# Splitting each Laplacian row's vector work around the low halves, and reordering the handover to the experts

## What was changed

`laplacian(b, n)` is split. `laplacian_terms` has the horizontal sum, its edge columns and the reaction product; `laplacian_sums` has the three scaled additions that end in `du`. In the four places where a row of batch b - 2 is worked off during the projections of batch b, the low halves of two mixed tiles now stand between the two parts, where they stood behind the whole row. In the last batch's attention the row is still done in one piece. The last batch gets slot columns of its own, so its slots are written without a wait for the scatter of the batch before it. Two of VectorE's weight low halves move behind `s_issued`, which GpSimd raises once the last scatter is issued. The first expert's rows are loaded in four strided parts, each with a semaphore, and transposed part by part instead of column block by column block.

```diff
--- before.py
+++ after.py
@@ -135,7 +135,7 @@
         cnt = sb("cnt", [P, E])
         base = sb("base", [P, E])
         trash = sb("trash", [P, KT])
-        slot_i = sb("slot_i", [P, KT], I32)
+        slot_i = sb("slot_i", [P, 2, KT], I32)
         b1_sb = sb("b1_sb", [P, E, KT])
         tok_f = sb("tok_f", [P, 2, KT])
         tok_i = sb("tok_i", [P, 2, KT], I32)
@@ -281,6 +281,8 @@
 
         s_act_on = sem("s_act_on")
         s_pool_on = sem("s_pool_on")
+        s_issued = sem("s_issued")
+        s_row = [sem(f"s_row{r}") for r in range(KT - 1)]
 
         s_we = [sem(f"s_we{i}") for i in range(2)]
         s_ein = [sem(f"s_ein{i}") for i in range(2)]
@@ -465,7 +467,11 @@
 
 
             sp.wait_ge(s_scat, 64 * B + N_ZERO)
-            load_rows(sp, Step(0, 0), 0)
+            for r in range(KT):
+                ins = sp.dma_start(rows_sb[:, 0, r * EW:(r + 1) * EW],
+                                   slots[0:CAP].rearrange("(p r) c -> p r c", r=KT)[:, r, :])
+                ins.then_inc(s_ein[0] if r == KT - 1 else s_row[r], 16)
+            sp.dma_start(b2_sb[:, 0, :], b2[0:1].to_broadcast([P, D])).then_inc(s_ein[0], 16)
             sp.wait_ge(s_ein[0], 32)
             load_rows(sp, Step(0, 0), 1)
             with sp.Fori(0, E // 2 - 1) as i:
@@ -847,7 +853,16 @@
             pe.wait_ge(s_rt, NR * B)
             pe.wait_ge(s_scat, 64 * B + N_ZERO)
             keep_at_work(16)
-            e_transpose(Step(0, 0), 0, True)
+            rows = rows_sb[:, 0, :].rearrange("p (r c) -> p r c", r=KT)
+            for r in range(KT):
+                if r == KT - 1:
+                    pe.wait_ge(s_ein[0], 32)
+                else:
+                    pe.wait_ge(s_row[r], 16)
+                for k in range(KT):
+                    last = pe.transpose(LOW[k][:, r * P:(r + 1) * P], rows[:, r, k * P:(k + 1) * P], ident)
+                    if r == KT - 1:
+                        last.then_inc(s_etr, 1)
             pair(Step(0, 0), True, False)
             with pe.Fori(0, E // 2 - 2) as i:
                 pair(Step(i, 1), False, False)
@@ -1209,9 +1224,13 @@
                                   ALU.subtract).then_inc(s_plo, 1)
 
             def laplacian(b, n):
+                laplacian_terms(b, n)
+                laplacian_sums(b, n)
+
+            def laplacian_terms(b, n):
+
                 r = LAP_ORDER[n]
                 y = x1h[:, r + 1, :]
-                s = b.index()
                 lhr, lqr = lh_of(b)[:, n % 2, :], lq_of(b)[:, n % 2, :]
                 if n == 0:
                     after_attention(dve, b + 1)
@@ -1222,6 +1241,12 @@
                 dve.tensor_scalar(lhr[:, 0:D:D - 1], y[:, 1:D - 1:D - 3], 2.0, None, ALU.mult).then_inc(s_lap, 1)
                 dve.wait_ge(s_lq, b.at(4, n + 1))
                 dve.tensor_tensor(lqr, lqr, y, ALU.mult).then_inc(s_lap, 1)
+
+            def laplacian_sums(b, n):
+
+                r = LAP_ORDER[n]
+                s = b.index()
+                lhr, lqr = lh_of(b)[:, n % 2, :], lq_of(b)[:, n % 2, :]
                 dve.wait_ge(s_lap, b.at(20, 5 * n + 3))
                 dve.scalar_tensor_tensor(lqr, lhr, zs[:, 0, bass.ds(s, 1)], lqr, ALU.mult, ALU.add).then_inc(s_lap, 1)
                 dve.wait_ge(s_lap, b.at(20, 5 * n + 4))
@@ -1334,11 +1359,8 @@
                 after(27)
                 step(dve.tensor_tensor(slot, slot, keep, ALU.mult))
                 after(28)
-                if is_last(b):
-                    dve.wait_ge(s_scat, 64 * (B - 1) + N_ZERO)
-                else:
-                    dve.wait_ge(s_scat, b.at(64, N_ZERO))
-                step(dve.tensor_tensor(slot_i[:], slot, trash[:], ALU.add))
+                dve.wait_ge(s_scat, (b - 1).at(64, N_ZERO) if is_last(b) else b.at(64, N_ZERO))
+                step(dve.tensor_tensor(slot_i[:, 1 if is_last(b) else 0, :], slot, trash[:], ALU.add))
                 step(dve.tensor_scalar(du_of(b)[:, :, META_TOKEN], trash[:], 1.0 - B * T, None, ALU.add))
                 step(dve.tensor_copy(du_of(b)[:, :, META_GATE], gate))
                 after(30)
@@ -1415,10 +1437,13 @@
                 if lap:
                     dve.wait_ge(s_halo, (b - 2).at(96, 96))
                     dve.wait_ge(s_scat, (b - 2).at(64, N_ZERO))
-                    laplacian(b - 2, 0)
+                    laplacian_terms(b - 2, 0)
                 if now:
                     mixed_low(b, 6)
                     mixed_low(b, 7)
+                if lap:
+                    laplacian_sums(b - 2, 0)
+                if now:
                     if not before:
                         p_low(PG_)
                     mixed_tile(b, 8)
@@ -1432,10 +1457,12 @@
                     mixed_tile(b, 10)
                     mixed_tile(b, 11)
                 if lap:
-                    laplacian(b - 2, 1)
+                    laplacian_terms(b - 2, 1)
                 if now:
                     mixed_low(b, 10)
                     mixed_low(b, 11)
+                if lap:
+                    laplacian_sums(b - 2, 1)
                 if before:
                     z_low(b - 1, 2)
                 if now:
@@ -1446,19 +1473,25 @@
                 if before:
                     z_low(b - 1, 3)
                 if lap:
-                    laplacian(b - 2, 2)
+                    laplacian_terms(b - 2, 2)
                 if now:
                     mixed_low(b, 12)
                     mixed_low(b, 13)
+                if lap:
+                    laplacian_sums(b - 2, 2)
+                if now:
                     if not before:
                         tables(0)
                     mixed_tile(b, 14)
                     mixed_tile(b, 15)
                 if lap:
-                    laplacian(b - 2, 3)
+                    laplacian_terms(b - 2, 3)
                 if now:
                     mixed_low(b, 14)
                     mixed_low(b, 15)
+                if lap:
+                    laplacian_sums(b - 2, 3)
+                if now:
                     if not before:
                         tables(1)
                 if before and now:
@@ -1479,10 +1512,10 @@
                     router(b - 2, 1)
                 if is_last(b - 2):
                     dve.wait_ge(s_pv, 16 * B)
-                    w_low(Step(0, 0), 0, 0)
                     router(b - 2, 0)
                     router(b - 2, 1)
-                    dve.wait_ge(s_scat, 64 * B + N_ZERO)
+                    dve.wait_ge(s_issued, 1)
+                    w_low(Step(0, 0), 0, 0)
                     w_low(Step(0, 0), 0, 1)
                     w_low(Step(0, 0), 1, 0)
                 if not now:
@@ -1635,7 +1668,7 @@
                 pool.sem_inc(s_pool_on, 1)
                 pool.wait_ge(s_scat, N_ZERO)
                 for r in range(KT):
-                    pool.indirect_dma_start(slots, bass.IndirectOffsetOnAxis(slot_i[:, r:r + 1], 0),
+                    pool.indirect_dma_start(slots, bass.IndirectOffsetOnAxis(slot_i[:, 1 if is_last(b) else 0, r:r + 1], 0),
                                             du_of(b)[:, r, :], None).then_inc(s_scat, 16)
 
             def body(b):
@@ -1649,6 +1682,7 @@
                     scatter(b - 2)
                 if is_last(b - 2):
                     scatter(b - 2)
+                    pool.sem_inc(s_issued, 1)
                 if not now:
                     return
                 r_decay(b, 1)
```

## The computation

```python
x = x + attn(einsum('bct,bcd->bdt', x, weights[subjects]), ...)
x = x + ffn(cond2(x, zX[:, None], zY[:, None], zR[:, None], 1, 1), ...)

# attn
xx = pad(x, ((0, 0), (1, 0), (0, 0)))[:, :T] - x
xk = x + xx * time_maa_k                      # the same for v, r and g: the "mixed" tiles
r = (xr @ Wr.T); k = (xk @ Wk.T); v = (xv @ Wv.T)
g = gelu(xg @ Wg.T)
def step(state, inp):
    rc, kc, vc = inp
    att = rc @ kc
    yc = att * Wmat @ vc + rc @ state * wb
    return ws * state + kc * wk @ vc, yc
out = groupnorm(y) * g @ Wo.T

# cond2
lap_x = yp_x[:, :, :-2] - 2.0 * y + yp_x[:, :, 2:]
lap_y = yp_y[:, :-2, :] - 2.0 * y + yp_y[:, 2:, :]
du_dt = zX * lap_x + zY * lap_y + zR * y * (1.0 - y)

# ffn, 8 experts, capacity 512 tokens each
idx = argmax(softmax(x @ Wr + br)); pos = cumsum(one_hot(idx))   # a token past the capacity is dropped
h = relu(expert_in @ W1 + b1)
out = (h @ W2 + b2) scattered back with its gate
```

## The kernel as it stood

| | before |
|---|---|
| time, median of 3 (us) | 1062.06 (1060.74 to 1066.14) |
| profiled execution: time / span (us) | 1058.86 / 1057.0 |
| TensorE matmul busy | 979.8 us, 93% |
| VectorE busy | 721.3 us, 68% |
| ScalarE busy | 501.8 us, 47% |
| GpSimd busy | 138.0 us, 13% |
| mean granted TensorE clock | 0.975 |
| TensorE waiting for `mix_lo` (VectorE) | 19.1 us, 13 times |
| TensorE waiting for the last scatter | 12.4 us, once |

### One profiled run, no edit

How to read it: one execution, slowest core, us unless ns; L and a number is a source line. 1 busy time by engine, 2 the same in 40 slices (tenths; PEclk the granted TensorE clock), 3 DMA queues, 4 the chain that set the end, 5 groups by cost and what they waited for, 6 DMA issues and landing times.

```text
span 1057.0 us, 18639 instructions
## 1 busy us (share of the span) xinstructions
PE 979.8 (93%) x7432; PEld 746.7 (71%) x7432; DVE 721.3 (68%) x1441; ACT 501.8 (47%) x807; POOL 138.0 (13%) x106
## 2 busy tenths in 40 slices
PE   6879999999999999999999999999988399999994
PEld 2666786678677767766785777677867388878883
DVE  2775763785879488857948794887598656475642
ACT  3753762573376238435733762384344044444430
POOL 0003010000200010011002000100202303242422
PEclk9889999999999999999999999999999699999997
DMA  8008404002400420140024004101612264857643
GB/s 265 32 18 318 186 1 140 2 1 81 140 2 1 146 76 1 45 145 32 1 84 138 1 1 161 61 2 54 222 31 95 102 237 91 249 107 235 151 66 40
DMA packets 38980, 99.36 MB, mean 94 GB/s; under 512 B 5890, under 2 KB 6146, under 8 KB 34802
## 3 DMA queue, kind: packets, MB, share of 16 engines
q1 hardware_dynamic: 30034, 70.82, 19.7%
q0 software_dynamic: 8864, 27.40, 9.9%
HBM read 58.23 MB, written 35.78 MB: 89 GB/s over the span
## 4 chain that ended last, share of the span: by engine, by line
PE 61%; DVE 16%; ACT 8%; DMA 7%; issue 4%; SPq 1%; POOL 1%; ACTq 0%; DVEq 0%; POOLq 0%
PE bank L487 13%; PE bank L489 13%; PE bank L488 13%; PE bank L496 8%; DMA xw<-in_wcond 3%; PE bank L613 2%; PE bank L579 2%; PE bank L672 2%; PE bank L658 2%; ACT mix_hi L904 2%; DVE mixed_even L1195 2%; ACT mixed_even L894 2%; DMA w_raw<-in_w 2%; PE bank L680 1%; PE bank L553 1%
## 5 line engine op out<-in xcount | busy, mean ns | idle before, releaser
L487 PE MATMUL bank<-mix_hi,p_hi 128*128 128x512 f32 x384 | 156.1, 406 | 18.4 <-DVE mix_lo L1201 12.9
L489 PE MATMUL bank<-mix_hi,p_lo 128*128 128x512 f32 x384 | 150.5, 392 | 0.0
L488 PE MATMUL bank<-mix_lo,p_hi 128*128 128x512 f32 x384 | 150.3, 392 | 0.0
L496 PE MATMUL bank<-xw 128*128 128x512 f32 x224 | 104.8, 605 | 4.0 <-DMA xw<-in_wcond 4.0
L1619 POOL TENSOR_TENSOR rdec<-kr,rpow 128x512 f32<-128x512 f32 x24 | 31.2, 1323 | 552.4 <-PE bank L579 467.2
L487 PEld LDWEIGHTS bank<-mix_hi,p_hi 128*128 128x128 f32 x384 | 72.7, 189 | 37.3 <-DVE mix_lo L1201 18.0
L1351 DVE TENSOR_TENSOR att<-bank,decay 128x512 f32<-128x512 f32 x128 | 81.3, 682 | 22.5 <-PE bank L613 18.2
L489 PEld LDWEIGHTS bank<-mix_hi,p_lo 128*128 128x128 f32 x384 | 72.5, 189 | 15.6
L488 PEld LDWEIGHTS bank<-mix_lo,p_hi 128*128 128x128 f32 x384 | 72.7, 189 | 12.8
L1669 POOL DMA_INDIRECT out_rows<-res,tok_i x32 | 60.6, 1894 | 145.1 <-DVE res L1567 137.8
L496 PEld LDWEIGHTS bank<-xw 128*128 128x128 f32 x224 | 39.7, 189 | 50.8 <-issue 41.0
(11 more groups left out here) (185 smaller groups left out, 2161.4 us busy)
## 6 DMA issues: line engine op xcount, KB each, us to landing
w_raw<-in_w SPq DMA_DIRECT2D x16, 1024.0 KB, 13.3
slots<-du POOLq DMA_DIRECT2D x8, 1032.0 KB
rows_sb<-slots SPq DMA_DIRECT2D x8, 1032.0 KB, 7.6
xw<-in_x SPq DMA_DIRECT2D x32, 256.0 KB, 3.1
xw<-in_wcond SPq DMA_DIRECT2D x32, 256.0 KB, 3.5
x1h<-in_x SPq DMA_DIRECT2D x8, 1024.0 KB, 4.9
out_rows<-x1h SPq DMA_DIRECT2D x8, 1024.0 KB, 6.4
x1h<-x1h SPq DMA_DIRECT2D x16, 224.0 KB, 4.0
```

Source lines behind the costliest of these rows:

```text
L487: pe.matmul(dst, lhs_hi, rhs_hi, start=start, stop=False)
L488: pe.matmul(dst, lhs_hi, rhs_lo, start=False, stop=False)
L489: return pe.matmul(dst, lhs_lo, rhs_hi, start=False, stop=stop)
L496: last = pe.matmul(dst[:], xw[:, 0, r, m * P:(m + 1) * P], xw[:, 1, r, :], start=r == 0, stop=r == KT - 1)
```

## Timing with the edit

The edit cost 0.65% of the run time.

| | before | after |
|---|---|---|
| time, median of 10 runs each (us) | 1062.05 (1060.37 to 1066.14) | 1070.24 (1067.15 to 1072.52) |
| profiled execution: time / span (us) | 1058.86 / 1057.0 | 1072.33 / 1070.5 |
| mean granted TensorE clock | 0.975 | 0.966 |
| VectorE busy | 721.3 us | 718.1 us |
| TensorE waiting for `mix_lo` | 19.1 us, 13 times | 6.4 us, once |

The kernel became slower: the medians are 8.2 us apart, the means 7.0 us (1069.8 against 1062.9 us). The ratio of the times is 1.0065, with a 95% interval of 1.0052 to 1.0078. The profiled execution of before was 3.2 us under its median and that of after 2.1 us over its own, so the two traces stand 13.5 us apart, more than the kernels do. Much of that surplus is probably in the clock: the profiled execution of after had a mean granted clock of 0.966, and the middle of its ten runs is 0.970.

The account below looks back on a forecast made before the run. The prediction took TensorE to bound the projections. From 1062.1 us it added 3.5 us lost in six batches and took off 0.8 us gained at the handover: 1064.8, rounded to 1064 us, range 1056 to 1068.

Parts of the forecast that it names:

- Step 1: In the projections TensorE's waits for low halves in six Laplacian batches go: 2.15 us a batch, 12.9 us gross.
- Step 2: At the first transpose of du, the later x1h load gives the gain back: 0.6 us later a batch, 3.5 us lost.
- Step 3: Whole kernel: 1062.1 + 3.5 lost in six batches - 0.8 gained at the handover = 1064.8, rounded to 1064 us.
- Step 4: Handover to the experts: last scatter, warming matmuls and transposes 2.1 us earlier, first bank 1.4 us delayed, net gain 0.8 us.
- The other side: In the projections: x1h load does not bind, most of 12.9 us stays, about 1050 us; faster by over 0.5%: 0.21.

Follow-up runs that it names:

- the handover's part alone: The kernel before with all of the change but the split (slot columns, weights' low halves behind s_issued, four row loads transposed by parts): 1064.08 us, ratio 1.0011.

## Review

### Why the prediction was wrong

The prediction was 1064 us, with 1056 to 1068 as the range; measured were 1070.24 against 1062.05 us.

**The main cause.** The three scaled sums of the last Laplacian row moved behind two low halves, and on the last of them hangs the load of `x1h`, and on that the residual and TensorE's first transpose of `du`. TensorE no longer waited for low halves (12.9 us of such waits went in six batches, 2.15 us in each) and came to that transpose sooner, where it now stood for 2.6 to 3.4 us (16.7 us in six batches). A batch whose clock held gained nothing by this (96.36 against 96.29 us), and behind four of the six waits the clock fell from 2.4 to 1.2 GHz, which cost 1.1 to 2.4 us a batch. The split alone measured 1067.93 us against 1062.92. With the same split and the transposes of `du` (and the logits' products behind them) one tile later in TensorE's order it took 1049.88 us, and with three rows split and the last row left in one piece 1051.26 us. One edit moves the end of that chain, the other its start, and both turn the loss into a gain.

**Step 1, right: the waits for low halves go.** Two waits a batch, 12.9 us in all, were forecast to vanish. They did: of 19.1 us in 13 waits only the one at the start was left, with 6.4 us.

**Step 2, right in its mechanism, its loss too large: the gain is given back at the load of `x1h`.** The prediction read 0.5 us of slack between the residual and the transpose and forecast that TensorE would be held there. It forecast an idle of 2.7 us a batch (from 445.3 to 448.0); measured were 2.56 to 3.42 us. The delay of the last sum was overstated: 1.1 us forecast, while from the first operation of the first row to the load it was 441.26 - 410.98 = 30.28 us before and 445.77 - 415.02 = 30.75 us after, 0.5 us more. From ScalarE's four evacuations, which follow TensorE, the load does come 1.86 us later (5.55 against 3.69 us), but they themselves come 1.35 us sooner, more than the 0.7 us of idle gaps that the prediction set against its delay. The net of a batch with the clock held was +0.1 us (96.36 against 96.29 us), where +0.6 was forecast, 3.5 us in six.

**Step 3, the step that failed: the sum ended at the waits.** It gave a stall of 2.7 us on a TensorE otherwise busy all the time no price beyond its length: the clock is no term of the sum, and no reason is given. The traces show a price: the clock stood at 0.5 behind four of six such waits, and a batch with a fall took 97.9 to 98.75 us instead of 96.4 to 96.8. The times agree: with the split alone, whose batches break even where the clock holds, the kernel was 5.0 us slower, with three falls in its trace; the windows of granted clock give 1.7 us for one, 5.1 us for three. The two kernels with waits of 0.94 us or less there, or none, had no fall at any of their twelve transposes. The clock varies from run to run in every kernel: over ten runs of the changed one its mean was 0.966 to 0.974, over 17 runs of the kernel before 0.968 to 0.976, so the number of falls in one trace is only a sample.

**Step 4, the handover, mis-sized by about 2 us.** Forecast was 2.1 us earlier, 1.4 us back for transposing by parts, net 0.8 us gained (0.7 by these two terms). Measured with the handover's part alone: 2.3 us gained up to the slot write; 1.9 us lost since two of the last four scatters took 1.9 us instead of 0.96 beside the weights' low halves that had been moved there; 1.3 us lost from the warming products to the first `xt_hi`; the kernel took 1064.08 us against 1062.92, a difference not clear of the noise (ratio 0.9998 to 1.0024). The prediction left the second term out, though the trace of before had shown it: the first scatter ran from 826.29 for 2.25 us beside a weight low half, the next two took 0.97 and 0.96 us.

**The other side.** That VectorE would follow the earlier TensorE, that the load would land sooner and the time be about 1050 us was given as the way to faster. In the changed kernel VectorE did follow, but the work put ahead of the last sum took more (1.86 us) than following gave (1.35 us). With the last row left in one piece this other side came true, with the transposes where they were: the time from load to load fell from 96.29 to 94.86 us in the fifth batch, and the kernel took 1051.26 us.

### What to carry to other kernels

When waits of the bounding engine are to be taken away, look for the next thing that this engine needs and read how long before its use it was ready: here 0.5 us. That slack is no bound by itself. What counts is whether the chain behind that thing follows the earlier engine: with nothing put into the chain it did, and 11.7 us were won (1062.92 to 1051.26 us), while with two low halves and the wait for a high half put ahead of the load (1.86 us) nothing was. An operation that starts a load belongs ahead of work whose result is needed later than the load. Several short waits can be cheaper than one long one of the same sum: two waits of 0.6 and 1.5 us a batch brought no fall of the clock in the six batches of the trace of before, and one of 2.6 us or more brought seven in the twelve batches of the changed kernel and of the one with the split alone.

### What the hardware showed that was not expected

- A stall of about 2.7 us in TensorE's dense stream brought the granted clock to 0.5 in some batches and not in others with nearly the same wait: in the changed kernel there was a fall behind waits of 2.56, 2.69, 2.71 and 3.42 us and none behind 2.62 and 2.65 us; in the kernel with the split alone a fall behind 2.62, 2.73 and 2.73 us and none behind 2.57, 2.65 and 2.67 us. Waits of 0.70 to 0.94 us brought none in six batches, and those of 0.57 to 1.55 us for low halves in the kernel before none in six.
- GpSimd's indirect store of 128 rows took 0.96 us alone and 1.89 us beside VectorE's subtraction of 128 x 2048 elements, and the one that began within 0.01 us of such a subtraction still took 0.96 us.
- A semaphore that GpSimd raises behind its last indirect store in program order came up while three of the four stores had still to start: VectorE, which waited for it, began `w_lo` at 847.54, and the stores began at 847.55, 848.82 and 851.01. So it was no sign that the stores' work on GpSimd was over. Spans on GpSimd are rough, but the start of `w_lo` is VectorE's.
